# New orders for all engines, earlier x loads, and a relu on ScalarE in place of a min on VectorE, in a recurrent layer with routed experts

## The chip, the core and the metric

The kernel runs on one core of a Trainium2 chip. A core has five engines with instruction queues of their own: TensorE (PE, matrix products), VectorE (DVE), ScalarE (ACT), GpSimd (POOL), and SyncE (SP), which here only issues DMAs. They run side by side and wait for one another through semaphores. The metric is the device time of one execution in microseconds (us); lower is better.

## What is computed

x is 2 sequences of 2048 tokens with 128 features. The layer is a recurrence over tokens (RWKV) with its gated second half, a layer norm, and then a router that sends each token to one of 8 experts, at most 512 tokens each. Cut to what matters:

```python
h = layer_norm(x)                       # ln1
k, v, r = mix(h) @ w_tk, mix(h) @ w_tv, sigmoid(mix(h) @ w_tr)
# scan over the tokens, per channel, state (aa, bb, pp):
#   p = max(pp, u + k); e1 = exp(pp - p); e2 = exp(u + k - p)
#   y = (e1 * aa + e2 * v) / (e1 + e2);  pp2 = max(pp + w, w + k) + log(bb2) ...
x1 = x + r * y
h2 = layer_norm(x1)                     # ln2
x2 = x1 + sigmoid(mix(h2) @ w_cr) * (square(relu(mix(h2) @ w_ck)) @ w_cv)
x3 = layernorm(x + x2)
idx = argmax(softmax(x3 @ wg)); place = count of earlier tokens with the same idx
y = gate * (gelu(x3 @ w1[idx] + b1) @ w2[idx] + b2)   # only if place < 512, else 0
out = layernorm(x3 + y)
```

## The kernel before

The 4096 tokens go in 8 chunks of 512 (0 to 3 are the first sequence, 4 to 7 the second). Each chunk passes through a chain of stages on four engines. Then come the experts: the tokens have been written into a table `disp` in device memory, grouped by expert, and are read back, multiplied and scattered to the output.

What sets the order is a table `ORDER` with one string per engine. An entry such as `m1:2` is stage m1 of chunk 2; each engine runs its string from left to right, and each stage begins with the semaphore waits that it needs. So a stage whose input is late holds up everything behind it on its engine. The stages, in the order in which a chunk meets them:

- **ln1** (DVE, L651, statistics of four 128-token tiles), **ln1m** (DVE, L657, mean and variance; POOL, L365 to L384, reciprocal root and normalised `xn`; PE, transposes into `ps_ta`; ACT, L495, `hT`).
- **kmm, vmm, rmm** (PE, L1058 and L1059): k into `ps_k`, v and r into the same bank `ps_vr`, one after the other; ACT copies v out (L525) and takes tanh of r (L532).
- **m1** (DVE, L716, first scan, a running maximum), **m2** (L724), **m3** (DVE, L730 and L731, min and max with 0; ACT, L501 and L502, two exponentials), **s** (DVE, L740, second scan; ACT, L507, logarithm, before which a table of functions is loaded).
- **d1** (DVE, L746, `LS`), **d2** (DVE, L755, `AB = min(LS, 0)`; ACT, L515 to L518: exp(-LS), exp of the min, tanh), **bv** (L762), **aa** (L771, third scan), **df, yq, yy, ry** (L780 to L802), `ry` transposed on PE into `ps_tb`.
- **x1** (DVE, L811), **x1s** and **x1m** (L651, L657: statistics of x1; then POOL normalises `x2n`, PE transposes it, ACT makes `h2T` and `cx`, L560 and L566), **xx** (POOL, L414, x + x1).
- **ck** (DVE, L829; PE, L1110, half of the hidden layer), **kk1** (the other half), ACT relu and square (L577, L580), **cr** (PE, L1123; ACT, L594), **cv** (PE, L1134, 32 passes into `ps_cv`).
- **p2** (DVE, L873), **zz, zs, zm** (L880, L651, L657; POOL, rstd), **x3** (DVE, L908; PE transposes; ACT, L601), **lg** (PE, L1147), the router on DVE **r0 to r4, rc, ri, oh** (L923 to L969) with the ranks on PE (L1158 to L1162, stage `oh`), and **r4** on POOL: four indirect DMAs (L433) that scatter the chunk's rows to `disp`.
- **hot** (PE, L1172): products that nobody reads, put in to keep PE's clock up. **wh** (ACT) and **wl** (DVE, L837) split the experts' weights into two parts.

POOL's string interleaves ln1m, x1m, xx, zm and the scatters r4. SP issues, in this order: x of chunks 0 and 1 and the weights, x of chunk 2 (L297), eight fills of `disp` (L308), x of chunks 3 to 7 (L297), the experts' w2. After the eighth chunk's third scan it loads w1; when all scatters have landed it reads `disp` back (L324), and the expert stage starts. The scan stages of chunk c need those of chunk c - 1, and most buffers are double, so chunk c waits for chunk c - 2 to leave them.

## Time and profile before

| what | before |
|---|---|
| time, median of 3 runs | 275.6 us (275.33, 275.6, 278.92) |
| the profiled execution's own time | 273.08 us |
| its span in the profile | 271.3 us |
| PE busy | 229.1 us (84%) |
| DVE busy | 203.2 us (75%) |
| ACT busy | 159.8 us (59%) |
| POOL busy | 176.9 us (65%) |
| mean granted clock of PE | 0.949 |

The span in 40 slices of 6.8 us each. A digit is the busy share of a slice in tenths (9 is 90% or more), PEclk is the clock granted to PE in tenths of full speed (1.0 is 2.4 GHz, 0.5 is 1.2 GHz):

```profile
PE   5888698969999799999979899869899999998000
DVE  3769979987999979999966597863226777768940
ACT  2186676778999779999932866037464444443000
POOL 5450969699996756778965888577001677777650
PEclk9999979999999999999968999999999999999755
DMA  7999400000000000101481001011694011011010
```

The first 28 slices (to about 191 us) are the eight chunks, the rest is the expert stage. A PE that shows as busy is not PE at its peak, since matrix products overlap and their ends are modelled.

### The profile page before, as it was taken

To read this page: it belongs to the slowest core of one execution; us is meant where nothing else is said; L and a number is where in the kernel's file an instruction comes from. 1 tells how busy PE (TensorE), PEld (TensorE's weight loads), DVE (VectorE), ACT (ScalarE), POOL (GpSimd) and SP (SyncE) were. 2 spreads that over 40 slices of the span, in tenths; PEclk is the share of its full clock that TensorE was granted. 3 is DMA by queue.
4 is the path that set the end of the run, shared out by engine and by line. 5 is a ranking of instruction groups with operands and counts; after the bars stand their busy time and mean duration, and the time that the engine had idled before them with its cause. 6 is when DMAs were issued, how large, how long until landed. Compare 5 with 4: busy or idle time off the path is not lost.

```text
span 271.3 us, 4455 instructions
## 1 busy us (share of the span) xinstructions
PE 229.1 (84%) x1350; PEld 173.9 (64%) x1350; DVE 203.2 (75%) x735; ACT 159.8 (59%) x267; POOL 176.9 (65%) x236
## 2 busy tenths in 40 slices
PE   5888698969999799999979899869899999998000
...
DVE  3769979987999979999966597863226777768940
ACT  2186676778999779999932866037464444443000
POOL 5450969699996756778965888577001677777650
PEclk9999979999999999999968999999999999999755
DMA  7999400000000000101481001011694011011010
GB/s 193 255 211 290 107 0 1 1 2 1 0 0 2 0 1 2 39 0 33 138 260 40 2 27 36 16 41 34 178 323 131 22 38 38 32 39 32 30 39 9
DMA packets 26600, 17.94 MB, mean 66 GB/s; under 512 B 2311, under 2 KB 24347, under 8 KB 26576
## 3 DMA queue, kind: packets, MB, share of 16 engines
...
q0 software_dynamic: 2048, 3.67, 4.0%
...
q10 hardware_dynamic: 144, 0.02, 0.1%
...
## 4 chain that ended last, share of the span: by engine, by line
PE 42%; POOL 20%; DVE 16%; issue 8%; DMA 5%; SPq 5%; ACT 1%; POOLq 0%; DVEq 0%
PE ps_cv L1134 7%; POOL x2n L384 7%; PE ps_cv L1194 5%; PE ps_cr L1194 4%; POOL rs L366 4%; POOL disp L433 4%; DVE st L651 3%; PE ps_h L1110 3%; SPq L308 3%; DMA x_raw<-in_x_dram 3%; PE ps_tb L1053 3%; PE ps_ta L1053 3%; POOL lnw L365 2%; PE ps_h L1172 2%; PE ps_vr L1058 2%
## 5 line engine op out<-in xcount | busy, mean ns | idle before, releaser
L433 POOL DMA_INDIRECT disp<-rows,sidx x32 | 34.6, 1081 | 12.9 <-issue 8.4
L366 POOL TENSOR_TENSOR rs<-lnw,mhalf 128x4 f32<-128x4 f32 x30 | 33.2, 1108 | 2.5
L1134 PE MATMUL ps_cv<-wcv_sb,kk 128*128 128x128 f32 x256 | 31.9, 286 | 0.0
L1134 PEld LDWEIGHTS ps_cv<-wcv_sb,kk 128*128 128x128 f32 x256 | 31.4, 203 | 0.5 <-issue 0.5
L1110 PE MATMUL ps_h<-cx,wck_sb 128*128 128x512 f32 x64 | 30.6, 600 | 0.0
L365 POOL TENSOR_SCALAR lnw<-mv 128x4 f32<-128x4 f32 x30 | 11.3, 377 | 27.8 <-DVE mv L657 26.4
L636 ACT ACTIVATE kk<-ps_h,vcol 128x512 f32<-128x512 f32 x16 | 11.0, 688 | 25.6 <-PE ps_h L1219 25.4
L384 POOL TENSOR_SCALAR x2n<-x,rs,nmr 128x128 f32<-128x128 f32 x32 | 24.0, 762 | 0.9
L454 POOL DMA_INDIRECT out_dram<-xn,tid x18 | 18.1, 1003 | 8.9 <-DVE xn L1020 5.0
L376 POOL TENSOR_SCALAR nmr<-mv 128x4 f32<-128x4 f32 x15 | 7.5, 497 | 24.1 <-DVE mv L657 24.1
L577 ACT ACTIVATE kk<-ps_h 128x512 f32<-128x512 f32 x32 | 17.9, 590 | 3.1 <-PE ps_h L1110 3.0
L1110 PEld LDWEIGHTS ps_h<-cx,wck_sb 128*128 128x128 f32 x64 | 11.2, 190 | 10.5 <-issue 9.4
L384 POOL TENSOR_SCALAR xn<-x_raw,rs,nmr 128x128 f32<-128x128 f32 x28 | 17.3, 633 | 0.8
L454 POOL DMA_INDIRECT out_dram<-x2n,tid x14 | 14.0, 1000 | 5.7 <-issue 3.1
L1058 PE MATMUL ps_vr<-hT,wm_sb 128*128 128x512 f32 x32 | 17.3, 625 | 0.0
L1172 PEld LDWEIGHTS ps_h<-ident 128*128 128x128 f32 x136 | 16.0, 192 | 1.9 <-issue 1.9
L580 ACT ACTIVATE kk<-kk 128x1024 f32<-128x1024 f32 x16 | 16.9, 1057 | 0.5
L1059 PE MATMUL ps_vr<-hT,wm_sb 128*128 128x512 f32 x32 | 17.2, 621 | 0.0
L1194 PEld LDWEIGHTS ps_cv<-w_sb,kk 128*128 128x128 f32 x144 | 16.7, 192 | 0.8 <-ACT kk L636 0.5
L1194 PE MATMUL ps_cv<-w_sb,kk 128*128 128x128 f32 x144 | 17.0, 276 | 0.1
L1172 PE MATMUL ps_h<-ident 128*128 128x128 f32 x136 | 16.5, 276 | 0.0
L651 DVE BATCH_NORM_STATS2 st<-z 128x6 f32<-128x128 f32 x64 | 14.0, 279 | 0.3
...
## 6 DMA issues: line engine op xcount, KB each, us to landing
...
disp<-rows,sidx POOLq DMA_INDIRECT x32, 2.3
```

Source lines behind the costliest of these rows:

```text
L366: last = g.tensor_tensor(dst, w, mhalf[:, 0:w.shape[1]], ALU.pow)
L384: last = g.tensor_scalar(dst(j), src(j), rs[:, k, p, j:j + 1], nmr[:, k, p, 1, j:j + 1], ALU.mult, ALU.add)
L433: g.indirect_dma_start(out=disp[:, :], out_offset=bass.IndirectOffsetOnAxis(ap=sidx[p][:, j:j + 1], axis=0), in_=rows[:, t0[c] + j, :], in ...
L454: g.indirect_dma_start(out=out_rows, out_offset=bass.IndirectOffsetOnAxis(ap=tid[:, e, j0 + j:j0 + j + 1], axis=0), in_=eo[u % NEO][:, j, ...
L577: a.activation(kk[p][:, f, 0:ntok[c]], ps_h[f % 2][:, 0:ntok[c]], ACT.Relu).then_inc(s("relu"), 1)
L651: last = v.bn_stats(st[k][i % 2][:, j, :], src(j))
L1058: t_.matmul(dst[:, 0:ntok[c]], wm_sb[:, r, 0, :], hT[c % 2][:, 1:ntok[c] + 1], start=True, stop=False)
L1059: t_.matmul(dst[:, 0:ntok[c]], wm_sb[:, r, 1, :], hT[c % 2][:, 0:ntok[c]], start=False, stop=True)\
L1110: t_.matmul(ps_h[f % 2][:, 0:ntok[c]], wck_sb[:, f * P:(f + 1) * P], cx[c % 2][:, 0:ntok[c]], start=True, stop=True).then_inc(s("hmm"), 1)
L1134: last = t_.matmul(ps_cv[:, j * C:(j + 1) * C], kk[p][:, f, j * TILE:(j + 1) * TILE], wcv_sb[:, f, :], start=(f == 0), stop=(f == FB - 1))
L1172: t_.matmul(ps_h[0][:, 0:P], ident[:, :], ident[:, :], start=True, stop=True)
L1194: last = t_.matmul([ps_cv, ps_cr][u % 2][:, j * C:(j + 1) * C], kk[p][:, f, t], w2_sb[:, e, f, :], start=(f == 0), stop=(f == FB - 1))
```

## The change

Three things, all in one edit. First, new strings in `ORDER` for DVE, PE, ACT and POOL. Second, SP issues the loads of x for chunks 3 to 7 right behind that of chunk 2, and the eight fills of `disp` after them. Third, `D2_ON = "AAAAAAAA"`: in every chunk DVE's `min(LS, 0)` (d2) is left out, and ACT takes relu(-LS) in its place and then exp of the negative of that, which is the same number. A second switch, `M3_ON`, is there too, but stands at "D" for all chunks and changes nothing but the form of a wait count. (x2a, x3a and x2d are empty stages in both kernels.)

```diff
@@ ORDER
-    dve="""x2d:0 ln1:0 ln1m:0 ln1:1 n1:0 ln1m:1 ln1:2 m1:0 m2:0 m3:0 n1:1 ln1m:2 s:0 m1:1 ln1:3 m2:1 d1:0 d2:0
+    dve="""ln1:0 ln1m:0 n1:0 ln1:1 ln1m:1 ln1:2 ln1m:2 ln1:3 m1:0 m2:0 m3:0 s:0 ln1:4 ln1m:3 m1:1 d1:0 m2:1
...
@@ sync: loads ahead of the fills
-            load(2)
+            for c in range(2, NCH):
+                load(c)
             sp.wait_ge(s("fillset"), 2)
             for e in range(E):
                 sp.dma_start(disp_t[e], fill[:, :, :]).then_inc(s("disp_fill"), 16)
-            for c in range(3, NCH):
-                load(c)
...
@@ scalar: delta(c)
+                if D2_ON[c] == "A":
+                    a.activation(AB[p][:, 0, 0:n], LS[p][:, 0:n], ACT.Relu, scale=-1.0).then_inc(s("abneg"), 1)
                 a.activation(AB[p][:, 1, 0:n], LS[p][:, 0:n], ACT.Exp, scale=-1.0)
-                act.wait_ge(s("abin"), c + 1)
-                a.activation(AB[p][:, 0, 0:n], AB[p][:, 0, 0:n], ACT.Exp).then_inc(s("abexp"), 1)
+                if D2_ON[c] == "A":
+                    act.wait_ge(s("abneg"), D2_ON[:c + 1].count("A"))
+                    a.activation(AB[p][:, 0, 0:n], AB[p][:, 0, 0:n], ACT.Exp, scale=-1.0).then_inc(s("abexp"), 1)
...
@@ vector: d2(c)
+                if D2_ON[c] == "A":
+                    return
                 dve.wait_ge(s("delta"), deltas(c))
                 v.tensor_scalar(AB[p][:, 0, 0:n], LS[p][:, 0:n], 0.0, None, ALU.min).then_inc(s("abin"), 1)
```

What follows shows the strings as instructions at three places. On VectorE, the program's beginning, before the change, from the first mean and variance to the first scan (`st` statistics, `mv` mean and variance, `wm_sb` mixed weights, `xn` normalised x, `Mx` the first scan's result; the buffer numbers are those of the tiles):

```order
L657 BN_AGGR mv10<-st0_0 128x2 x4
L651 BN_STATS st0_1<-x_raw 128x6 x4
...
L693 TENSOR_SCALAR xn0<-x_raw,mv10,rs 128x128 x4
...
L657 BN_AGGR mv11<-st0_1 128x2 x4
L651 BN_STATS st0_0<-x_raw 128x6 x4
L703 MEMSET Mx0 128x1
L716 SCALAR_TENSOR_TENSOR Mx0<-vcol,ps_k 128x512
```

And now:

```order
L676 BN_AGGR mv10<-st0_0 128x2 x4
...
L712 TENSOR_SCALAR xn0<-x_raw,mv10,rs 128x128 x4
...
L670 BN_STATS st0_1<-x_raw 128x6 x4
L676 BN_AGGR mv11<-st0_1 128x2 x4
L670 BN_STATS st0_0<-x_raw 128x6 x4
L676 BN_AGGR mv10<-st0_0 128x2 x4
L670 BN_STATS st0_1<-x_raw 128x6 x4
L722 MEMSET Mx0 128x1
L735 SCALAR_TENSOR_TENSOR Mx0<-vcol,ps_k 128x512
```

The statistics of chunk 1 moved behind the first normalisation, and the mean of chunk 2 and the statistics of chunk 3 moved ahead of the first scan.

On VectorE, much later, where chunk 3 is routed and chunk 7 leaves the recurrence; before (`x` from `ps_tb` is x1 of chunk 7, `sm`, `loc`, `ohr`, `rows` are stage r2 of chunk 3, which needs the ranks from PE). x1 of chunk 7 stands ahead of these rows, behind the mean of chunk 4:

```order
L908 TENSOR_SCALAR rows<-z,mv,rs 128x128 x4
L945 TENSOR_REDUCE sm<-ex 128x4
L947 TENSOR_TENSOR loc<-ps_cr,oh 128x32
L948 TENSOR_REDUCE ohr<-oh 128x8
L951 RECIPROCAL rows<-sm 128x4
L953 TENSOR_REDUCE loc<-loc 128x4
L651 BN_STATS st_1<-x 128x6 x4
L829 SCALAR_TENSOR_TENSOR cx<-h2T,vcol,cx 128x512
L837 TENSOR_TENSOR w1lo_sb<-EF,w1hi_sb 128x512
L873 SCALAR_TENSOR_TENSOR z<-thc,ps_cv 128x512
```

And now:

```order
L933 TENSOR_SCALAR rows<-z,mv,rs 128x128 x4
L970 TENSOR_REDUCE sm<-ex 128x4
L972 TENSOR_TENSOR loc<-ps_cr,oh 128x32
L973 TENSOR_REDUCE ohr<-oh 128x8
L976 RECIPROCAL rows<-sm 128x4
L978 TENSOR_REDUCE loc<-loc 128x4
L836 SCALAR_TENSOR_TENSOR x<-ps_tb,x_raw 128x512
L670 BN_STATS st_1<-x 128x6 x4
L676 BN_AGGR mv<-st_1 128x2 x4
```

x1 of chunk 7 now comes right behind the ranks of chunk 3, with its statistics and mean at once after it; the mixing `ck:6` (L829) and the split of weights no longer stand between. On PE the string reads here, before, `x3:3 x1m:6 lg:3 ry:7 cv:5 oh:3 x3:4 cr:6 ck:6`, and now `x3:3 rmm:7 x1m:6 lg:3 cv:5 oh:3 ry:7 ck:6 x3:4`: the transposes `ry:7` went behind `cv:5`, and `rmm:7`, which stood nine stages ahead of `x1m:6`, now stands right before it.

On GpSimd, the end of the chunk phase, before (L365 and L366 are the reciprocal root of a zm stage, `disp<-rows,sidx` the scatters, four to a chunk):

```order
L433 DMA disp<-rows,sidx 4096x130 x4
L365 TENSOR_SCALAR lnw<-mv 128x4
L366 TENSOR_TENSOR rs<-lnw,mhalf 128x4
L433 DMA disp<-rows,sidx 4096x130 x4
L365 TENSOR_SCALAR lnw<-mv 128x4
L366 TENSOR_TENSOR rs<-lnw,mhalf 128x4
L433 DMA disp<-rows,sidx 4096x130 x12
```

And now:

```order
L436 DMA disp<-rows,sidx 4096x130 x4
L417 TENSOR_TENSOR x_raw<-x_raw,x 128x512
L368 TENSOR_SCALAR lnw<-mv 128x4
L369 TENSOR_TENSOR rs<-lnw,mhalf 128x4
L436 DMA disp<-rows,sidx 4096x130 x8
L368 TENSOR_SCALAR lnw<-mv 128x4
L369 TENSOR_TENSOR rs<-lnw,mhalf 128x4
L436 DMA disp<-rows,sidx 4096x130 x8
```

Behind the last reciprocal root, that of chunk 7, stood the scatters of chunks 5, 6 and 7; now those of chunk 5 stand ahead of it. On PE the last group of idle products, `hot:7`, moved from the string's end to ahead of the transposes `x3:7`.

## Rows read from the trace of the kernel before

**Rows 1.** Timeline of the start: SP's loads, VectorE's idle time in brackets, GpSimd's wait

```profile
4.36 3.96 SPq L308 DMA_DIRECT2D disp<-fill  x3
...
13.26 4.29 SPq L297 DMA_DIRECT2D x_raw<-in_x_dram  x3
...
20.55 0.87 DVE L651 BATCH_NORM_STATS2 st<-x_raw 128x6 f32<-128x128 f32 x4 [1.56 <-DMA x_raw<-in_x_dram]
...
26.92 0.55 POOL L376 TENSOR_SCALAR nmr<-mv 128x4 f32<-128x4 f32 x1 [7.30 <-DVE mv L657]
...
62.49 0.69 DVE L811 SCALAR_TENSOR_TENSOR x<-ps_tb,x_raw 128x512 f32<-128x512 f32 x1 [2.25 <-PE ps_tb L1053]
```

**Rows 2.** Busy us in stages: PE, PEld, DVE, ACT, POOL, then PE clock, DMA share, GB/s

```profile
0.00:10.00 10.00, 6.69 (x36) 6.45 (x36) 5.54 (x34) 1.85 (x3) 3.53 (x17) 1.00 0.85 228
10.00:62.49 52.49, 44.38 (x190) 26.55 (x191) 43.35 (x123) 35.62 (x55) 36.66 (x56) 0.97 0.44 94
60.00:75.00 15.00, 15.00 (x83) 10.32 (x81) 12.55 (x41) 12.34 (x21) 14.05 (x24) 1.00 0.00 2
75.00:90.00 15.00, 15.00 (x90) 10.86 (x88) 14.72 (x38) 14.69 (x24) 12.10 (x19) 1.00 0.00 1
...
120.00:135.00 15.00, 15.00 (x105) 11.91 (x104) 14.88 (x50) 14.10 (x23) 13.42 (x17) 1.00 0.22 64
```

**Rows 3.** Groups by line and shape: busy us, mean ns; then two rows of VectorE's timeline

```profile
L755 DVE TENSOR_SCALAR AB<-LS 128x512 f32<-128x512 f32 x8 | 3.5, 439 | 0.1
...
L517 ACT ACTIVATE AB<-AB 128x512 f32<-128x512 f32 x8 | 5.0, 622 | 0.2 <-DVE AB L755 0.2
...
22.83 0.43 DVE L755 TENSOR_SCALAR AB<-LS 128x512 f32<-128x512 f32 x1
23.17 0.87 DVE L651 BATCH_NORM_STATS2 st<-x_raw 128x6 f32<-128x128 f32 x4
```

**Rows 4.** Timeline of GpSimd: x1m:5, scatters of chunk 1, x1m:6; and an undisturbed normalisation

```profile
17.86 1.76 POOL L384 TENSOR_SCALAR xn<-x_raw,rs,nmr 128x128 f32<-128x128 f32 x4
...
116.58 0.20 POOL L376 TENSOR_SCALAR nmr<-mv 128x4 f32<-128x4 f32 x1 [1.99 <-DVE mv L657]
...
123.55 1.31 POOL L433 DMA_INDIRECT disp<-rows,sidx  x1 [0.17 <-issue]
...
133.11 4.17 POOL L384 TENSOR_SCALAR x2n<-x,rs,nmr 128x128 f32<-128x128 f32 x4
```

**Rows 5.** TensorE by stretch: busy us and granted clock; then one transpose and two cv stages

```profile
58.00:60.00 2.00, 0.35 (x3) 1.00 0.00 0
...
36.00:38.00 2.00, 2.00 (x4) 0.50 0.00 0
...
138.00:140.00 2.00, 2.00 (x12) 0.50 1.06 367
...
137.33 0.80 PE L1053 MATMUL ps_ta<-ident,x2n 128*128 128x128 f32 x4 [1.98 <-POOL x2n L384]
...
62.46 3.57 PE ps_cv L1134 x32
...
140.58 5.51 PE ps_cv L1134 x32
```

**Rows 6.** Timeline of VectorE and GpSimd at the end of the chunk phase; chain of the last scatter

```profile
146.24 0.19 DVE L947 TENSOR_TENSOR loc<-ps_cr,oh 128x32 f32<-128x32 f32 x1 [2.66 <-PE ps_cr L1162]
...
149.47 0.38 DVE L657 BATCH_NORM_AGGREGATE mv<-st 128x2 f32<-128x6 f32 x4
...
170.44 0.69 DVE L873 SCALAR_TENSOR_TENSOR z<-thc,ps_cv 128x512 f32<-128x512 f32 x1 [1.79 <-issue]
...
173.27 0.19 POOL L365 TENSOR_SCALAR lnw<-mv 128x4 f32<-128x4 f32 x1 [2.31 <-DVE mv L657]
...
174.81 1.36 POOL L433 DMA_INDIRECT disp<-rows,sidx  x1 [0.20 <-issue]
...
189.26 2.19 DMA disp<-rows,sidx
```

More of the change, by code:

```diff
@@ L27 @@
 X3_ON = "DDDDDDDD"
+M3_ON = "DDDDDDDD"
+D2_ON = "AAAAAAAA"
 DROP_ON_DVE = 2
@@ new lines @@
+    r3:3 p2:5 zz:5 zs:5 zm:5 r4:3 r0:4 wl:0 x3:5 r1:4 rc:4 ri:4 ck:7 oh:4 wl:1 p2:6 r2:4 zz:6 zs:6 zm:6
+    r3:4 r4:4 r0:5 r1:5 rc:5 x2d:4 ri:5 oh:5 r2:5 x3:6 wl:2 r3:5 wl:3 r4:5 p2:7 r0:6 r1:6 rc:6 x2d:5
+    zz:7 zs:7 ri:6 x2d:6 zm:7 oh:6 wl:4 wl:5 r2:6 x3:7 r3:6 r4:6 wl:6 wl:7 r0:7 r1:7 rc:7 ri:7 oh:7 r2:7
+    r3:7 r4:7 x2d:7""",
+    pe="""ln1m:0 kmm:0 vmm:0 ln1m:1 kmm:1 rmm:0 hot:0 ln1m:2 vmm:1 hot:1 kmm:2 rmm:1 hot:2 ry:0 ln1m:3 vmm:2
+    rmm:2 kmm:3 hot:3 hot:4 x1m:0 hot:5 vmm:3 ln1m:4 ck:0 ry:1 rmm:3 kmm:4 kk1:0 cr:0 vmm:4 cv:0 x1m:1
@@ new lines @@
+    rmm:4 ln1m:5 ry:2 cr:1 ck:1 kmm:5 kk1:1 ln1m:6 vmm:5 kmm:6 ry:3 x1m:2 cv:1 x3:0 ck:2 cr:2 rmm:5 lg:0
+    ln1m:7 kk1:2 kmm:7 ry:4 x1m:3 cv:2 vmm:6 oh:0 ck:3 cr:3 kk1:3 x3:1 rmm:6 ry:5 lg:1 vmm:7 x1m:4 cv:3
+    oh:1 ck:4 cr:4 x3:2 kk1:4 x1m:5 lg:2 cv:4 ry:6 ck:5 oh:2 cr:5 kk1:5 x3:3 rmm:7 x1m:6 lg:3 cv:5 oh:3
+    ry:7 ck:6 x3:4 kk1:6 cr:6 x1m:7 lg:4 cv:6 oh:4 x3:5 ck:7 lg:5 kk1:7 oh:5 cr:7 x3:6 cv:7 lg:6 hot:6
+    oh:6 hot:7 x3:7 lg:7 oh:7""",
+    act="""x2a:0 ln1m:0 ln1m:1 m3:0 vmm:0 s:0 rmm:0 d2:0 vmm:1 ln1m:2 m3:1 s:1 rmm:1 d2:1 x3a:0 x2a:1 vmm:2
```

71 lines of the change are left out of this document (38 added, 33 removed).

## The prediction

> **What bounds the kernel now.** I read the busy time by stage first. Up to 62.5 us no engine is full: VectorE is busy 43.35 of 52.49 us, so it idles 9.1 us [rows 2]. From 60 to 135 us TensorE, VectorE and ScalarE are all close to full: 15.0, 14.72 and 14.69 of 15 us between 75 and 90, and 15.0, 14.88 and 14.10 between 120 and 135 [rows 2]. There no single engine is the bound; an engine that gets ahead soon waits for another. Then the timeline of the start: what VectorE and GpSimd wait for is data. The load of chunk 3 is issued at 13.26, behind eight fills that begin at 4.36, and VectorE waits 1.56 us for it at 20.55. The mean of chunk 3 comes at 26.5, so GpSimd has stood idle for 7.30 us when it starts to normalise it at 26.92 [rows 1]. After 135 us a chain is left over. GpSimd finishes x2n of chunk 6 at 137.3 (133.11 + 4.17) [rows 4]; TensorE waited 1.98 us for it and then runs at half clock [rows 5]; VectorE waits 2.66 us for the ranks of chunk 3 while the statistics of chunk 7's x1 stand behind them, so their mean begins at 149.47; cv of chunk 7 ends at 170.4; and twelve scatters in a row, from 174.81, end with the one at 189.26 [rows 6]. What follows that scatter, the 80 us of the expert stage, has the same instructions in both kernels.
>
> So the question is how much earlier the last scatter is issued. I walked the new order by hand: every stage starts when its engine is free and its input is there, with the durations of before from start to start. The text gives the landmarks of that walk.
>
> **The start, about 4.1 us gained.** The fills hold 2.1 MB. Without them, chunk 3's x has 1.84 MB ahead of it and in it, which at the 228 GB/s of the first 10 us [rows 2] takes 8.1 us from 1.3 us on, plus some us of latency: I put its landing at 11 us, bounded by 9.7 (when chunk 2's, issued just ahead, was already there) and by the 20.5 of before. VectorE reads it at 11.35, in the time before the first scan at 12.5, and chunks 4 and 5 are there when their turn comes. What is late next: the statistics of chunk 1 now come behind the first normalisation, so its mean comes 0.45 us later, its hT too, and ScalarE does that hT ahead of the exponentials of chunk 0; VectorE then waits 2.0 us for them. In the walk VectorE idles 4.0 us up to x1 of chunk 2, where before it idles 9.1, of which about 1 us is small gaps that stay: 4.1 us gained. TensorE is then ahead by more than that in work done, since xn of chunk 3 no longer comes late.
>
> **The relu, 1.0 us gained by then, about nothing later.** The min takes 439 ns, of which 0.34 us passes until the next instruction starts (22.83 to 23.17) [rows 3]: eight times 0.34 is 2.7 us off VectorE, 1.0 for the three chunks up to that point. The relu's price has no row of its own. The nearest is the exp on the same tile, 622 ns, 0.54 from start to start [rows 3], so 4.3 us more on ScalarE. The bounds are nothing, if it hides behind waits, and 8 x 0.62 = 5.0 us, if all of it is on the path. It sits ahead of both exponentials, so bv's input comes 0.54 us later in each chunk; ScalarE has 15.0 - 12.34 = 2.7 us of idle time left between 60 and 75, but 0.3 between 75 and 90 [rows 2]. I take the lead to be neither raised nor lowered by it after 62 us: what VectorE saves, ScalarE asks for. The Trainium skill (ScalarE: Activation LUTs, rules for kernel authors) says to put relu, max and min on VectorE and not on ScalarE. Per instruction this trace agrees, 439 against 622 ns [rows 3]; by that rule alone this part would be a loss.
>
> **The middle, lead down to about 3.5 us.** At x1 of chunk 2 the lead is 5.1 us. The walk brings the mean of chunk 5's x1 to 112.7, against 116.5 before [rows 4]: 3.8 us. There the order on GpSimd decides. It took 7.0 us for x1m:5 (116.58 to 123.55), then 5.3 for four scatters, 1.4 for a reciprocal root and 7.0 for x1m:6, 20.7 in all [rows 4]; now xx of chunk 5, 1.3 us, comes in ahead of x1m:6. The last normalisation should run faster, since VectorE runs out of work at about 133: four tiles take 1.76 us undisturbed and 4.17 here [rows 4]; I take 1 us off. That gives 112.7 + 20.7 + 1.3 - 1.0 = 133.7, against 137.3: 3.6 us. The Trainium skill (SBUF, section on who interferes with whom) says that a VectorE instruction with two SBUF inputs blocks a GpSimd one that reads SBUF; the two durations fit that.
>
> **The join, 1.7 us gained.** From x2n:6 to the mean of chunk 7's x1 it took 149.5 - 137.3 = 12.2 us. Now: transposes 0.8, logits of chunk 3 1.5, cv:5 5.5 (TensorE waits some 3 us for x2n:6, so I keep the half clock), ranks and ry:7 0.7, then x1, statistics and mean 1.8 to the start of the latter at about +10.5. With full clock cv would take 3.57 in place of 5.51 [rows 5], 1.9 us more gained. Lead 5.3 us. From there to the end of cv:7 I find no stage that moves onto or off the path: 20.4 us in both.
>
> **The end, 1.5 us gained.** Before, the reciprocal root of chunk 7 is at 173.27 and twelve scatters of 1.28 us follow it [rows 6]. Now cv:7 ends at 165.1 and p2 to zm end at about 168.5. The scatters of chunk 5 run from 163.9 to 169.0, so the root waits 0.5 us and ends at 170.3; x3 of chunk 7 ends at 171.5 and holds the index of chunk 6 until 172.0; its scatters take until 177.3. hot:7 (about 3.7 us on TensorE) now stands ahead of the transposes of chunk 7 and delays them by 2 us, so the last index is ready at 178.1 and the last scatter ends at 183.4, against 190.2. Lead 6.8 us.
>
> **Sum.** 4.1 + 1.0 - 1.5 + 1.7 + 1.5 = 6.8 us. A walk sees each wait at its shortest, so I take 6.0. The profiled execution took 273.08 us, which gives 267.1; the median of the runs lies 2.5 us above it, 275.6, which gives 269.6.
>
> **Rivals.** (a) The lead is lost in the middle. Three engines are nearly full from 60 to 135 us and ScalarE gets 2.7 us more for the five chunks there; if it becomes the bound, x1m:5 comes no earlier than before and only join and end remain, 3.2 us less what hot:7 and xx cost: 273.5. For it: 14.69 of 15 [rows 2]; against it: ScalarE was idle for 2.7 us just before. (b) The loads do not come earlier than VectorE asks for them, or the 2.0 us wait grows: 4.1 us less, 273.7. I join it with (a). (c) TensorE's clock, the case that ends slower. It is 0.5 at 36 to 38 and at 138 to 140, the latter just behind the wait of 1.98 us, while it held through the 1.65 idle us of 58 to 60 [rows 5]. The walk has gaps of 2.4 us before x1m:5 and 3 us before x1m:6, and, since hot:7 no longer follows the last ranks, a gap of some 2 us before the expert stage. If it falls at the first and the last too, cv:4 and what is around it cost 2 to 3 us, and the first expert and a half at half clock 6 us or more: over 8 us in all, 278. From three falls on it decides; one alone leaves the forecast faster. (d) More is kept: the clock holds at x1m:6 and GpSimd runs undisturbed there, 1.9 and 2.4 us more: 265.3.
>
> **Chances.** Forecast (267.5 to 272) 0.48; (a) and (b) 0.24; (d) 0.17; (c) 0.09; something else 0.02. A difference of 2% is 5.5 us, about what a measurement of this kernel can tell from no change; faster by that is below 270.1. That takes in (d) and somewhat over half of the forecast: 0.45. Slower by 2% is (c) alone, 0.08. The range leaves out (c) and the far ends: 264.5 to 275.5.
>
> **What would show each step.** Chunk 3's statistics on VectorE before the first scan, without a DMA wait; GpSimd normalising chunk 3 before 24 us in place of 30.7; x1 of chunk 2 with cv:0, bv:3 and aa:3 already done; eight relus near 0.6 us and no min on L755's place; x1m:5 on GpSimd starting near 113; x2n:6 done near 134; no wait of the statistics of chunk 7 behind the ranks; only eight scatters behind the last root; the last scatter issued near 182. It is wrong if ScalarE has no idle time from 60 to 135 us, or if the granted clock is 0.5 in the first part of the expert stage.

## The result, and the profile after

| kernel | median us | runs | span and time of the profiled run |
|---|---|---|---|
| before | 275.47 | 275.12 to 278.92 (4) | 271.3, 273.08 |
| after | 263.87 | 263.12 to 264.42 (4) | 262.4, 264.15 |

The changed kernel is faster: ratio 0.959, interval [0.955, 0.963]. That is 11.6 us where 6.0 were forecast, and 5.7 us under the predicted 269.6, below the low end of the range. In the profiled spans the gain is 8.9 us. The ratios in this text leave out runs more than 1.5% above the fastest of their kernel, and beside the experiments this holds for 46 of the 71 runs of the kernel before, so there the medians of all runs come first and the ratio behind them.

Busy time by stage of the changed kernel, the stages of [rows 2] (the second ends at x1 of chunk 2, now at 63.80):

```profile
0.00:10.00 10.00, 6.17 (x37) 5.79 (x38) 5.00 (x28) 2.47 (x4) 3.43 (x16) 1.00 0.84 232
10.00:63.80 53.80, 50.93 (x239) 32.05 (x238) 49.83 (x139) 43.55 (x69) 44.00 (x65) 0.97 0.43 91
60.00:75.00 15.00, 14.88 (x66) 8.67 (x65) 14.82 (x38) 12.49 (x19) 10.99 (x17) 1.00 0.00 0
75.00:90.00 15.00, 13.74 (x79) 9.56 (x77) 14.86 (x39) 14.52 (x24) 12.29 (x18) 1.00 0.00 1
...
120.00:135.00 15.00, 14.62 (x100) 11.40 (x100) 12.18 (x51) 10.81 (x20) 13.19 (x18) 1.00 0.34 103
```

VectorE idles 53.80 - 49.83 = 4.0 us up to x1 of chunk 2, where it was 9.1, and TensorE is busy for 50.93 us there, where it was 44.38 [rows 2]. From 120 to 135 us the engines have idle time again: VectorE 2.8 us, ScalarE 4.2 and TensorE 0.4, where VectorE had 0.1, ScalarE 0.9 and TensorE none.

The landmarks of the walk, from the timelines of the changed kernel: statistics of chunk 3 and its normalisation, x1 of chunk 2, GpSimd's x1m:5 and x1m:6, TensorE at x1m:6 and at cv of chunk 5, the mean of chunk 7's x1, the logits of chunk 6 behind cv of chunk 7, the first scatter of chunk 6 and the last scatter, TensorE at the experts' first transposes:

```profile
11.60 0.84 DVE L670 BATCH_NORM_STATS2 st<-x_raw 128x6 f32<-128x128 f32 x4
...
21.28 2.38 POOL L387 TENSOR_SCALAR xn<-x_raw,rs,nmr 128x128 f32<-128x128 f32 x4
...
63.80 0.68 DVE L836 SCALAR_TENSOR_TENSOR x<-ps_tb,x_raw 128x512 f32<-128x512 f32 x1
...
114.07 0.19 POOL L379 TENSOR_SCALAR nmr<-mv 128x4 f32<-128x4 f32 x1
...
129.73 2.63 POOL L387 TENSOR_SCALAR x2n<-x,rs,nmr 128x128 f32<-128x128 f32 x4
...
131.63 1.02 PE L1084 MATMUL ps_vr<-hT,wm_sb 128*128 128x512 f32 x2
132.49 0.60 PE L1078 MATMUL ps_ta<-ident,x2n 128*128 128x128 f32 x4
132.93 0.96 PE L1172 MATMUL ps_cr<-wg_sb,x3T 128*128 128x8 f32 x8
133.74 3.82 PE L1159 MATMUL ps_cv<-wcv_sb,kk 128*128 128x128 f32 x32
...
140.35 0.38 DVE L676 BATCH_NORM_AGGREGATE mv<-st 128x2 f32<-128x6 f32 x4
...
162.40 0.96 PE L1172 MATMUL ps_cr<-wg_sb,x3T 128*128 128x8 f32 x8
...
170.83 1.29 POOL L436 DMA_INDIRECT disp<-rows,sidx  x1 [2.42 <-DVE sidx L994]
...
180.11 0.97 POOL L436 DMA_INDIRECT disp<-rows,sidx  x1 [0.30 <-issue]
...
185.33 0.63 PE L1078 MATMUL ps_ta<-ident,x_raw 128*128 128x128 f32 x4 [1.33 <-DMA x_raw<-disp]
```

Against [rows 1], [rows 4] and [rows 6]: the wait for chunk 3's load is gone, x1m:5 is 2.5 us earlier, x2n of chunk 6 ends at 132.36 instead of 137.28 (4.9 us), the mean of chunk 7's x1 begins 9.1 us earlier, and the last scatter is issued 9.15 us earlier. TensorE had a wait of 1.98 us and a half clock at x1m:6 [rows 5]. Now the product rmm of chunk 7 (to 132.5) stands right in front, there is no wait, and the clock is 1.00. cv of chunk 5 takes 3.8 us; read from the same kind of row (140.37, 5.72) it took 5.7 before.

The granted clock (the third number from the end) at x1m:6 and in two stretches of TensorE at the end:

```profile
133.00:139.00 6.00, 6.00 (x53) 5.51 (x53) 5.01 (x19) 4.28 (x9) 4.90 (x5) 1.00 1.04 338
...
168.00:170.00 2.00, 2.00 (x21) 2.00 (x20) 1.52 (x9) 0.00 (x0) 0.41 (x1) 1.00 0.00 0
170.00:180.00 10.00, 8.13 (x39) 4.70 (x38) 6.70 (x34) 3.75 (x9) 7.12 (x7) 1.00 0.08 26
```

The relu and the exp behind it, by line and shape (mean ns, then idle time before):

```profile
L529 ACT ACTIVATE AB<-LS 128x512 f32<-128x512 f32 x8 | 5.0, 622 | 1.4 <-DVE LS L769 1.4
L530 ACT ACTIVATE AB<-LS 128x512 f32<-128x512 f32 x8 | 4.9, 617 | 0.0
```

The relu costs what the exp on the same tile cost, 622 ns.

### The profile page after: what moved, and what is told of

It is laid out like the page before. It is cut to its first block, busy times and chain, and to the rows that moved or that the text cites. A ratio compares the mean times of both kernels' runs of the same rounds, so it can differ in the third digit from the quotient of the medians.

```text
span 262.4 us, 4455 instructions
## 1 busy us (share of the span) xinstructions
PE 225.3 (86%) x1350; PEld 169.3 (65%) x1350; DVE 202.5 (77%) x727; ACT 162.9 (62%) x275; POOL 175.2 (67%) x236
## 4 chain that ended last, share of the span: by engine, by line
PE 24%; POOL 13%; DVE 11%; issue 7%; DMA 2%; ACT 1%; POOLq 0%; SPq 0%; DVEq 0%
POOL disp L436 6%; PE ps_cv L1219 6%; PE ps_cr L1219 4%; PE ps_cv L1159 3%; POOL x2n L387 2%; POOL rs L369 2%; DVE st L670 2%; PE ps_h L1242 1%; DMA x_raw<-disp 1%; PE ps_h L1244 1%; PE ps_h L1243 1%; PE ps_ta L1078 1%; DVE z L1023 1%; PE ps_tb L1078 1%; PE ps_cr L1172 1%
## 5 line engine op out<-in xcount | busy, mean ns | idle before, releaser
L368 POOL TENSOR_SCALAR lnw<-mv 128x4 f32<-128x4 f32 x30 | 9.1, 302 | 32.9 <-DVE mv L676 31.5
L1159 PE MATMUL ps_cv<-wcv_sb,kk 128*128 128x128 f32 x256 | 30.2, 276 | 0.0
L1159 PEld LDWEIGHTS ps_cv<-wcv_sb,kk 128*128 128x128 f32 x256 | 29.3, 192 | 0.5 <-ACT kk L599 0.2
L387 POOL TENSOR_SCALAR x2n<-x,rs,nmr 128x128 f32<-128x128 f32 x32 | 21.2, 672 | 0.9
L387 POOL TENSOR_SCALAR xn<-x_raw,rs,nmr 128x128 f32<-128x128 f32 x28 | 20.3, 734 | 0.8
L1083 PE MATMUL ps_vr<-hT,wm_sb 128*128 128x512 f32 x32 | 16.9, 608 | 0.7 <-ACT V L544 0.7
L1084 PE MATMUL ps_vr<-hT,wm_sb 128*128 128x512 f32 x32 | 16.3, 592 | 0.0
L417 POOL TENSOR_TENSOR x_raw<-x_raw,x 128x512 f32<-128x512 f32 x8 | 11.3, 1407 | 4.9 <-DVE x L836 4.9
```

The lines of the kernel that those rows point to most:

```text
L387: last = g.tensor_scalar(dst(j), src(j), rs[:, k, p, j:j + 1], nmr[:, k, p, 1, j:j + 1], ALU.mult, ALU.add)
L1083: t_.matmul(dst[:, 0:ntok[c]], wm_sb[:, r, 0, :], hT[c % 2][:, 1:ntok[c] + 1], start=True, stop=False)
L1159: last = t_.matmul(ps_cv[:, j * C:(j + 1) * C], kk[p][:, f, j * TILE:(j + 1) * TILE], wcv_sb[:, f, :], start=(f == 0), stop=(f == FB - 1))
```

## The experiments

The experiments were measured in six groups, each with the kernel before beside it: its medians are 275.5, 275.0, 276.9, 276.4, 278.0 and 277.2, its single runs 270.1 to 283.0. The changed kernel's 263.9 is from the result above and 264.1 from the fourth group, so a difference from it is one between groups. Most experiments have four runs.

### The three parts apart

**The early loads alone**, in the orders of before:

```diff
-            load(2)
+            for c in range(2, NCH):
+                load(c)
             sp.wait_ge(s("fillset"), 2)
...
-            for c in range(3, NCH):
-                load(c)
```

> The kernel before with one edit: x of chunks 3 to 7 is loaded ahead of the fills; all orders and VectorE's min stay. Theory A (the orders decide, the load only makes them possible): VectorE loses its 1.56 us wait for chunk 3, but the mean of chunk 3 stands behind aa:0 in the old string (26.48 us), so GpSimd starts chunk 3 no earlier than about 25; gain 0 to 2 us, 273.5 to 275.5. Rival B (late data alone held up the start): GpSimd starts chunk 3 early and 4 us or more are gained, 271.5.

Measured: 273.39 (269.59 to 275.52, 10 runs) against 275.53, ratio 0.989 [0.983, 0.996].

**The relu alone**, in the orders of before and with the late loads:

```diff
+                if D2_ON[c] == "A":
+                    a.activation(AB[p][:, 0, 0:n], LS[p][:, 0:n], ACT.Relu, scale=-1.0).then_inc(s("abneg"), 1)
```

> The kernel before with one edit: relu on ScalarE in place of VectorE's min in all chunks, old orders and old loads. Theory A (what VectorE saves, ScalarE asks for): within 1.5 us of before, 274 to 277. Rival B (VectorE is the bound): 2.7 us faster, 272.8. Rival C (ScalarE is the bound from 60 to 135 us): 3 to 4 us slower, 279.

Measured: 277.17 (272.20 to 278.07, 4 runs) against 275.53. With runs this far apart that does not tell the relu from no change.

**The changed kernel with the late loads** (the first diff reversed):

> The changed kernel with the loads of chunks 3 to 7 back behind the fills, new orders and relu kept. Theory A: VectorE's string now has the statistics of chunk 3 ahead of the first scan, so the first scan waits for the load at about 20.5 in place of 12.4 us, and the whole chunk phase starts some 8 us later: 270 to 273. Rival B (early work is not on the path, later stages take up the slack): under 3 us slower than the changed kernel, below 267.

Measured: 274.08 (272.52 to 276.99, 10 runs) against 275.53, ratio 1.012 [1.007, 1.018]: no better than the kernel before, and 10.2 us more than the changed one. In its timeline VectorE stands at the statistics of chunk 3, which the new order puts ahead of the first scan:

```profile
22.07 0.87 DVE L671 BATCH_NORM_STATS2 st<-x_raw 128x6 f32<-128x128 f32 x4 [10.40 <-DMA x_raw<-in_x_dram]
22.86 1.22 DVE L736 TENSOR_TENSOR_SCAN Mx<-vcol,ps_k 128x512 f32<-128x512 f32 x1
```

The lag behind the changed kernel is 9.5 us at x1 of chunk 2 (73.33 instead of 63.80), 9.8 at x1 of chunk 7 (148.42 instead of 138.65) and 9.8 at the last scatter (189.89 instead of 180.11). So what is lost at the start is lost at the end: nothing between 20 and 180 us takes it up. (The profile is of the longest run, 277.0 us; the 3 us more by which its span is longer stand behind the last scatter, where the clock fell from 196 to 203.)

**The changed kernel with the min on VectorE**:

```diff
-D2_ON = "AAAAAAAA"
+D2_ON = "DDDDDDDD"
```

and, in VectorE's string, each d2 right behind its d1.

> The changed kernel with VectorE's min again in place of ScalarE's relu; each min stands right behind d1 of its chunk. Theory A (a trade of no worth): within 1.5 us of the changed kernel's 263.9. Rival B (the relu is a large part of the gain because VectorE has no idle time from 60 to 127 us): 2.5 to 4 us slower, 266.5 to 268. Rival C (ScalarE was the bound): 1.5 to 3 us faster.

Measured: 267.21 (265.90 to 269.42, 4 runs), ratio 0.967 [0.960, 0.975]. The relu is worth some 3.3 us here. At scan 1 of chunk 7 the kernel is 1.8 us behind the changed one (91.88 against 90.05), at x1 of chunk 5 it is 3.8 behind (110.05 against 106.27), and at the last scatter 4.0. In between TensorE waits 2.26 us for VectorE and then runs at half clock:

```profile
91.85 1.11 PE L1078 MATMUL ps_tb<-ident,Y 128*128 128x128 f32 x4 [2.26 <-DVE Y L827]
...
92.00:95.00 3.00, 3.00 (x15) 3.00 (x16) 2.93 (x6) 1.87 (x5) 0.00 (x0) 0.50 0.00 0
```

In the changed kernel the wait at that place is 1.3 us, and the clock holds. This profile is of the slowest of the four runs, so not every run need have that fall.

**Relu and early loads, orders of before**:

> The orders of before, with the relu on ScalarE and the early loads. So far, against 275.5 of before: early loads alone 273.4 (-2.1), the relu alone 277.2 (+1.7). Theory (the relu pays only where ScalarE is not the one that is waited for, which the new orders see to): the two add up, 275.1 (273.5 to 276.5), so nearly all of the 11.6 us is in the orders and what they make of the other two. Rival (the relu was dear only because of the late loads): with the loads early it saves VectorE its 2.7 us here too, 271 to 272.

Measured: 273.72 (270.38 to 279.05, 4 runs) against 275.02, ratio 1.002 [0.977, 1.027]. Between the two theories, and its runs lie too far apart to choose. With the rest it makes a table of medians:

| | min, late loads | min, early | relu, late | relu, early |
|---|---|---|---|---|
| orders of before | 275.5 | 273.4 | 277.2 | 273.7 |
| new orders | not run | 267.2 | 274.1 | 263.9 |

The early loads are worth 2.1 us with the old orders and 10.2 with the new, which were laid out for them. With the loads early, the new orders are worth 6.2 us with the min and 9.8 with the relu: most of the gain. The relu in the old orders is not settled: 1.6 us dearer with the late loads and 0.3 with the early ones, with runs that lie 6 to 9 us apart.

### The clock

**Before, with the gap ahead of x1m:6 filled** by 16 dummy products (`WARM = {6: 16}`):

```diff
             def x1s(c):
+                if c in WARM:
+                    freed(pe, "x1m", c, *ta_users)
+                    for _ in range(WARM[c]):
+                        t_.matmul(ps_ta[:, 0:P], ident[:, :], ident[:, :], start=True, stop=True)
                 pe.wait_ge(*x2n_done(c))
```

> The kernel before with one addition: 16 dummy matmuls of 128x128 into a free PSUM tile while TensorE waits for x2n of chunk 6. They fill the 1.98 us gap at 135.3. Theory (the gap brings the half clock that stretches cv of chunk 5 from 3.57 to 5.51 us): no half clock behind 138 us, the transposes of chunk 6 start within 0.2 us of before, cv takes 3.6, and the front part ends 1.5 to 2 us earlier: 273.5 to 274. Rival (cv:5 is not on the path, or the clock falls all the same): 275.5.

Measured: 273.93 (272.39 to 276.50, 4 runs) against 275.02, ratio 1.009 [0.995, 1.022]. The time does not tell it from no change; the profile does. Timeline of TensorE, the granted clock behind it, and the mean of chunk 7's x1:

```profile
135.53 3.74 PE L1100 MATMUL ps_ta<-ident 128*128 128x128 f32 x32
139.11 0.60 PE L1054 MATMUL ps_ta<-ident,x2n 128*128 128x128 f32 x4
...
138.00:140.00 2.00, 2.00 (x21) 2.00 (x20) 0.62 (x6) 0.00 (x0) 1.83 (x3) 1.00 1.05 378
140.00:142.00 2.00, 2.00 (x20) 2.00 (x20) 0.94 (x4) 0.00 (x0) 0.25 (x1) 1.00 0.75 195
...
147.94 0.37 DVE L658 BATCH_NORM_AGGREGATE mv<-st 128x2 f32<-128x6 f32 x4
```

x1 of chunk 7 starts at 141.03, 0.4 us later than before, and its mean at 147.94, 1.5 us earlier. The clock is 1.00 there, cv of chunk 5 takes 3.7 us, and so does not hold up what stands behind it. The 16 fillers were too many, 3.74 us for a gap of 2: the transposes start at 139.11, 1.8 us later than before. From them to the mean it is 8.8 us, where it was 12.1, so full clock is worth 3.3 us at this place, of which the fillers took half back. Behind that the clock fell once more, at 179 to 182.

**Before, four gaps filled, far too much**: `WARM = {2: 16, 4: 12, 6: 16}` and `HOT[3] = 24`.

> The kernel before with dummy matmuls in four of TensorE's gaps: 18 more behind xn's wait of chunk 3 (gap of 2.6 us at 31.7), 16 at x1m of chunk 2 (2.1 us at 57.5), 12 at chunk 4 (1.6 us at 90.5), 16 at chunk 6 (2.0 us at 135.3). Nothing else is changed. Theory (the runs of before lie 2.5 us above its profiled one because in ordinary runs the clock falls at more of these gaps, as the profile of the kernel with the relu alone shows: five falls, 276.0): the median falls to 269.5 to 271.5 and the runs lie within some 2 us of each other, where those of before spread over 8.6. Rival (the offset has another cause): 273.5 to 274, no more than the filling at chunk 6 alone gives, with the spread of before.

Measured: 282.95 (282.43 to 284.52, 4 runs), ratio 1.045 [1.035, 1.055]. The sizes and two of the places were off. One filler takes 0.23 us and not half of that, since the profile counts two records for each. And the gaps at 57.5 and 90.5 belong to x1m of chunks 1 and 3, so the fillers at chunks 2 and 4 stood where TensorE had no gap; they took 3.84 and 2.84 us. The last scatter came 8.6 us later. It shows one thing: TensorE is on the path in the middle, where it is 15.0 of 15 us busy and where 6.7 us of fillers had no gap to stand in.

**The same with the right sizes and places**: `WARM = {1: 7, 3: 5, 6: 7}` and `HOT[3] = 14`.

> The kernel before with dummy matmuls of 128x128 in four of TensorE's gaps, of the size that the two earlier runs show they need (24 of them took 5.52 us, so one takes 0.23): 8 more ahead of xn of chunk 3 (gap 2.56 us), 7 at x1m of chunk 1 (2.1 us), 5 at chunk 3 (1.6 us), 7 at chunk 6 (1.98 us). Theory (ordinary runs of before are 2.5 us above its profiled run because the clock falls at more of its gaps): the level falls to 270 to 272, that is what the cv at full clock gives (1.9) and the falls that no longer come, and the runs lie within 3 us. Rival (the offset has another cause): 273.5, with the spread of before, 270 to 279. A third: falls are brought by other, shorter gaps as well, and the spread stays while the level falls by 1 to 2.

Measured: 273.98 (272.58 to 276.66, 10 runs), where the kernel before beside it is 276.87 (273.51 to 282.90, 13 runs), ratio 0.998 [0.992, 1.004]. The median falls by 2.9 us and the spread from 9.4 to 4.1; against the lower eight runs of before, which the ratio compares, nothing is gained. So the fillers take away the long runs and do not better the others. That is between the theory and the rival. What is left of the spread has another part: in its profile VectorE waits 4.67 us for chunk 3's late load, where the profile of before has 1.56 [rows 1].

The profile has the cleanest reading of x1m:6, since its fillers (1.73 us) end before x2n is there, which a wait of 0.42 us shows:

```profile
23.20 0.87 DVE L652 BATCH_NORM_STATS2 st<-x_raw 128x6 f32<-128x128 f32 x4 [4.67 <-DMA x_raw<-in_x_dram]
...
136.43 4.17 POOL L385 TENSOR_SCALAR x2n<-x,rs,nmr 128x128 f32<-128x128 f32 x4
...
140.65 0.66 PE L1054 MATMUL ps_ta<-ident,x2n 128*128 128x128 f32 x4 [0.42 <-POOL x2n L385]
...
149.54 0.37 DVE L658 BATCH_NORM_AGGREGATE mv<-st 128x2 f32<-128x6 f32 x4
```

From the end of x2n (140.60) to the mean it takes 8.9 us at full clock, in the order of before, against 12.2 with the half clock. In all four profiles of the old order without a filler at this place (before, early loads, relu, both) the clock fell there, between 136 and 143 us; in all three with a filler it held.

The mean granted clock of each run of the kernel before, over all 71 of them in the six groups, goes with its time:

| mean clock | runs | mean time us |
|---|---|---|
| 0.956 and more | 9 | 271.5 |
| 0.950 to 0.955 | 11 | 274.2 |
| 0.940 to 0.949 | 26 | 276.4 |
| 0.930 to 0.939 | 17 | 279.0 |
| under 0.930 | 8 | 281.3 |

The correlation of time and clock is -0.90, and within each of the six groups it lies between -0.78 and -0.97, so it is not made by differences between the groups. The kernel before has five waits of TensorE of 1.3 to 2.6 us between 25 and 137 us. In its profiled run the clock fell behind two of them; in that of the kernel with relu and early loads (279.05 us, clock 0.929) it fell at five places:

```profile
32.00:37.00 5.00, 4.00 (x12) 2.80 (x13) 2.55 (x12) 4.06 (x8) 2.16 (x3) 0.66 0.00 0
60.00:64.00 4.00, 4.00 (x13) 2.27 (x12) 0.39 (x1) 1.24 (x3) 3.81 (x8) 0.57 0.02 4
94.00:98.00 4.00, 4.00 (x9) 2.08 (x10) 2.90 (x12) 1.62 (x3) 2.32 (x3) 0.57 0.00 0
142.00:149.00 7.00, 7.00 (x36) 7.00 (x36) 3.20 (x17) 1.71 (x4) 4.15 (x6) 0.51 0.49 156
183.00:190.00 7.00, 5.82 (x33) 5.73 (x33) 4.82 (x28) 2.58 (x6) 5.38 (x6) 0.51 0.13 41
```

**The changed kernel once more**:

> The changed kernel, unaltered, measured again beside the next two and with a second profile, since the kernel before came out between 275.0 and 276.9 in the calls so far. Theory (its level hangs on where the clock falls, and it has only short gaps on TensorE): 263.5 to 264.7, runs within 2 us of each other, one or no half-clock stretch in the profile. Rival (the first measurement was a lucky one): 266 or a spread of 4 us or more.

Measured: 264.10 (263.15 to 266.18, 4 runs) against 276.44 (270.80 to 282.97, 8 runs), ratio 0.974 [0.963, 0.984]. The level and the narrow spread stand. The size of the gain hangs on the runs of the kernel before that it is read against: 11.6 and 12.3 us by the medians, 7.7 by the fastest runs here (270.80 and 263.15). In this profile the clock held at the start and fell once at 185 to 189; in the first it fell once at 16 to 19, which made the kernel 1.0 us later from there to the last scatter (180.11 against 179.13). TensorE's waits in both are at most 1.4 us behind the start.

**The changed kernel with rmm:7 where it stood before**:

```diff
-kk1:4 x1m:5
+kk1:4 rmm:7 x1m:5
...
-x3:3 rmm:7 x1m:6
+x3:3 x1m:6
```

> The changed kernel with the product rmm of chunk 7 (1.9 us on TensorE) taken from in front of x1m of chunk 6 and put where it stood before, in front of x1m of chunk 5. Theory (this product, which fills TensorE's wait for x2n of chunk 6, is why the clock held there): a gap of 1.5 to 2 us opens ahead of the transposes of x2n:6; if the clock falls behind it, cv of chunk 5 takes 5.5 in place of 3.7, and the time is 265.5 to 267; if the gap stays at 1.5 us and the clock holds, only the 1.5 us or so by which x1m:5 is held up remain, 264 to 265. Rival (GpSimd's x2n:6 alone sets that place): 263.9.

Measured: 266.27 (264.71 to 268.52, 4 runs), 2.2 to 2.4 us more. The wait ahead of x1m:6 is back, but shorter than expected:

```profile
132.85 0.66 PE L1078 MATMUL ps_ta<-ident,x2n 128*128 128x128 f32 x4 [1.28 <-POOL x2n L387]
...
133.00:139.00 6.00, 5.98 (x54) 5.67 (x54) 4.59 (x17) 4.88 (x10) 4.82 (x6) 1.00 0.99 326
```

The clock held behind 1.28 us in this profile. x1 of chunk 7 starts 1.5 us later than in the second profile of the changed kernel, in which the clock held at the start as it did here (139.13 against 137.67), and so does the last scatter (180.60 against 179.13). So the place of rmm:7 is worth 1.5 us as work done during a wait, and the fall that it could prevent was not seen here. This profile has its fall at 174 to 181, behind a wait of 1.2 us.

### The end

**The root of chunk 7 ahead of the scatters of chunk 5**, as before:

```diff
-    r4:4 r4:5 zm:7 r4:6 r4:7
+    r4:4 zm:7 r4:5 r4:6 r4:7
```

> The changed kernel with the root of chunk 7 back ahead of the four scatters of chunk 5 on GpSimd, as before. GpSimd then does the root at about 165.5 to 166.5 and twelve scatters of 1.28 us behind it, so the last one ends near 182 in place of 181.1. If the end of the front part is bound by GpSimd's row of scatters, the time is 265.0 (264.5 to 266). Rival: the scatters of chunk 6 wait for their index and not for the row (2.42 us idle before them in the changed kernel, released by VectorE, which writes x3 of chunk 7 first), and the earlier root brings x3 and that index forward: 263.9 or some tenths less.

Measured: 269.12 (267.23 to 270.38, 4 runs), 5.3 us more, where 1.1 were expected. GpSimd now stands idle for 4.8 us until the mean of chunk 7 is there, with the scatters of chunk 5 behind it, so the last scatter is issued 2.9 us later, at 183.00. The experts' first transposes then wait 4.3 us, and the clock falls behind that:

```profile
184.00:186.00 2.00, 0.03 (x1) 0.00 (x0) 0.72 (x4) 2.00 (x7) 0.00 (x0) 1.00 0.07 21
186.00:188.00 2.00, 0.00 (x0) 0.00 (x0) 0.15 (x1) 0.02 (x1) 0.00 (x0) 0.66 0.84 220
188.00:196.00 8.00, 7.04 (x20) 5.54 (x21) 1.54 (x4) 3.26 (x5) 0.00 (x0) 0.50 1.15 308
```

From the last scatter to the end of the span it is 85.6 us, where the changed kernel has 82.3: this half clock over the first expert costs 3.3 us.

**hot:7 back behind the last ranks**:

```diff
-    oh:6 hot:7 x3:7 lg:7 oh:7
+    oh:6 x3:7 lg:7 oh:7 hot:7
```

> The changed kernel with the 16 dummy matmuls hot:7 (3.8 us on TensorE) back behind the last ranks, as before. The transposes of x3 of chunk 7 then start at 169.6 in place of 170.7 and its index is ready at 174.2 in place of 175.3. Theory (the row of eight scatters from 170.83 on binds the end, which no index of chunk 7 holds up): 263.9, no change within 0.5 us. Rival (the delay by hot:7, which the prediction put at 2 us, is on the path): 262.3 to 262.8. Third (without hot:7 the clock holds less well over 163 to 170): half clock there or in the first expert, 265 or more.

Measured: 268.24 (267.17 to 269.24, 4 runs), 4.4 us more: the third theory. Now TensorE has a wait of 2.49 us ahead of x3 of chunk 7, and what comes behind it, hot:7 and the dummies ahead of the experts among it, starts at half clock. The last scatter, though, is only 0.5 us later:

```profile
168.00:170.00 2.00, 0.20 (x1) 0.21 (x2) 1.35 (x7) 0.00 (x0) 0.59 (x1) 0.95 0.00 0
170.00:180.00 10.00, 8.13 (x41) 7.64 (x41) 6.88 (x35) 3.27 (x8) 6.82 (x7) 0.50 0.09 26
...
180.60 0.97 POOL L436 DMA_INDIRECT disp<-rows,sidx  x1 [0.30 <-issue]
...
180.96 9.61 PE L1204 MATMUL ps_h<-wck_sb,ident 128*128 128x512 f32 x22
190.40 0.60 PE L1078 MATMUL ps_ta<-ident,x_raw 128*128 128x128 f32 x4
```

The dummies run until 190.4 and hold up the experts' first transposes, which in the changed kernel start at 185.3. That is 5.1 us, as much as the whole span is longer (267.5 against 262.4), and it splits up. hot:7 starts behind the ranks at 174.81; with the 3.7 us that it takes at full clock and the 9.7 of the dummies behind it TensorE would be free at 188.2, while the experts' rows would be there 5.2 us behind the last scatter as in the changed kernel, at 185.8. So 0.5 us is the scatter, 2.4 us is the place of hot:7, which now stands in front of the experts with no wait there to fill, and 2.2 us is half clock. No run leaves hot:7 out altogether.

**The index of chunk 6 ahead of x3 of chunk 7, and hot:7 last**:

```diff
-r2:6 x3:7 r3:6 r4:6
+r2:6 r3:6 r4:6 x3:7
```

and the diff of hot:7 above.

> The changed kernel with the index of chunk 6 (r3:6 r4:6 on VectorE) ahead of x3 of chunk 7, and hot:7 last on TensorE. The index of chunk 6 is then there at 168.2 in place of 170.0, so its scatters follow the root at 168.5 without the wait of 2.42 us; x3:7 comes 0.5 us later, its index at 174.7, and the last scatter ends at 174.9 + 3.8 + 1.0 = 179.7 in place of 181.1. Theory (that wait is the bound of the end): 262.5 (262 to 263). Rival (the path goes through x3 of chunk 7 alone): 263.9 or, with x3 later, 264.4. Clock: the gap ahead of the experts stays at some 1.3 us in both, so no fall is expected.

Measured: 267.04 (266.65 to 267.92, 4 runs). The wait of 2.5 us ahead of x3 of chunk 7 is the same as in the run above, the half clock shorter (171 to 177, there 170 to 180). What the index is worth does not show: the last scatter comes at 178.26, but the dummies hold TensorE until 188.2.

**xx of chunk 5 behind x1m of chunk 6**, in the changed kernel:

> The changed kernel with xx of chunk 5 (1.3 us on GpSimd) behind x1m of chunk 6 instead of ahead of it. x2n of chunk 6 is then ready 1.3 us earlier, at 131.1. Theory (TensorE is busy without a gap from 119 to 143 us, so x2n:6 is not waited for): no gain, 263.9 within 0.5 us. Rival (the chain over x2n of chunk 6, as the prediction walked it, sets the end): 262.6.

Measured: 264.66 (263.76 to 265.27, 4 runs). No gain: GpSimd's x2n:6 does not set that place any more.

**Both orders, hot:7 left in front, and then with 12 dummies in place of 16** (`HOT[7] = 12`):

> The changed kernel with xx of chunk 5 behind x1m of chunk 6, and with the index of chunk 6 ahead of x3 of chunk 7 on VectorE, but hot:7 left ahead of the transposes of x3:7, where it fills the gap of 2.5 us that let the clock fall when it was moved (267.0 and 268.2). Theory (the end of the changed kernel is bound by the wait of 2.42 us for the index of chunk 6, and then by the index of chunk 7): the scatters of chunk 6 start at 168.5, the last scatter ends at 180.3 in place of 181.1, no half clock from 167 to 180: 263.0 (262.6 to 263.7). Rival (some other gap opens and the clock falls): 265 or more.

> The kernel of e13 (index of chunk 6 ahead of x3 of chunk 7, xx of chunk 5 behind x1m of chunk 6) with 12 instead of 16 dummy matmuls in hot:7. They then end near 169.8 instead of 170.7, just when x3 of chunk 7 is there. Theory (what binds the end there is the index of chunk 7, for which GpSimd waited 2.12 us, and hot:7 is 0.9 us too long for the gap that it fills): the last scatter comes 0.9 us earlier and the clock still holds, 263.2 to 263.7. Rival (any gap left on TensorE there lets the clock fall, as without hot:7): 265.5 or more.

Measured: 264.38 (263.66 to 265.76, 4 runs) and 262.92 (262.62 to 264.26, 6 runs). In the first the wait for the index of chunk 6 is gone, no time is gained, and an almost equal wait stands at the index of chunk 7:

```profile
176.68 0.98 POOL L436 DMA_INDIRECT disp<-rows,sidx  x1 [2.12 <-DVE sidx L994]
```

In the second it is 1.23 us, and the last scatter is 1.7 us earlier (178.85 against 180.59). Of that 0.8 stood already at the root of chunk 7, since the clock had fallen at 16 us in the first profile and not in the second. So hot:7 did hold up the last index, and four dummies less give some 1 us. The clock fell at 172 to 175 in the second profile all the same.

**A filler ahead of kmm:1**: three dummies at TensorE's wait of 0.87 us at the start, and **both last edits together**.

```diff
-ln1m:1 kmm:1 rmm:0 hot:0        HOT[0] = 6
+ln1m:1 hot:0 kmm:1 rmm:0        HOT[0] = 3
```

> The changed kernel with hot:0 cut to 3 dummy matmuls and moved ahead of the first product of chunk 1 (kmm:1), where TensorE waits 0.87 us for ScalarE; the half clock of 16 to 20 us in the profile of the changed kernel follows that wait. Theory (that fall costs the 1.0 to 1.7 us which the stages of 16 to 20 us are longer by): 263 to 263.5. Rival (the start has slack on TensorE, or the clock falls elsewhere instead, as in the second profile of the same kernel, where it held at 16 us and fell at 185): 264.0, no difference.

> Both of the last edits together: e16_hot7_12 (262.9, its last scatter at 178.85 in place of 180.11) and e17_hot0_early (263.2, no fall at 16 us, its stages some 1.0 us earlier). Theory (the two act at different places and add up): 262.0 (261.5 to 262.6). Rival (one fall of the clock stays in each run, wherever the activity dips next, so that the start's microsecond is given back): 262.9.

Measured: 263.24 (263.03 to 265.03, 6 runs) and 262.90 (262.73 to 264.17, 6 runs). They do not add up. In the profile of the first the clock holds at 16 us and falls at 174; in that of the second it holds at 16 and falls twice later, at 145 and at 173, behind waits of 1.2 us. None of the thirteen profiles in the new orders is without a fall between 10 and 190 us: where it is kept away from one place, it shows at another. 262.9 is the fastest median of the study, 1 us below the changed kernel; the last three (262.9, 263.2, 262.9) cannot be told apart.

## Why the prediction was wrong

The direction was right, the size was not: 269.6 was forecast, 6.0 us faster than 275.6, and 263.9 was measured. Two steps failed most. The walk kept the half clock at the join, where it did not come. And the 2.5 us between the profiled run and the median of the kernel before were carried over as if they belonged to the measurement. In numbers the 5.7 us are 2.3 for the walk, whose lead at the last scatter was too small, 0.8 for the discount and 2.8 for the step to the median, less some 0.2, since the span gained less than the last scatter.

| | walk | measured |
|---|---|---|
| lead at x2n of chunk 6 | 3.6 | 4.9 |
| lead at the mean of chunk 7's x1 | 5.3 | 9.1 |
| lead at the last scatter | 6.8 | 9.15 |
| lead in the span | 6.8, taken 6.0 | 8.9 |
| median less profiled time | +2.5 | -0.3 |

- **The start was right in its way and somewhat low.** Chunk 3's statistics stand at 11.60 without a wait (the walk had 11.35), and GpSimd normalises chunk 3 from 21.28 on (forecast: before 24). VectorE idles 4.0 us up to x1 of chunk 2 with the small gaps in it, where the walk had 4.0 and about 1 us of small gaps on top: 5.2 us less idle than before, not 4.1. Its wait for the exponentials was 1.6 us and not 2.0. The late-load run shows that such a lead arrives whole at the end.
- **The relu was mis-sized.** "1.0 us gained by then, about nothing later" against 3.3 us in the new orders. VectorE is 14.8 to 14.9 of 15 us busy between 60 and 90, so what is taken off it counts (1.8 us by scan 1 of chunk 7), and behind the wait that this shortens, 1.3 in place of 2.3 us, the clock held (by x1 of chunk 5 the difference is 3.8 us). Its worth is no further term beside the leads in the table but a part of them. It rests on one comparison, of eight runs with four. The Trainium skill (ScalarE: Activation LUTs, rules for kernel authors) puts relu and min on VectorE and not on ScalarE. Per instruction the traces agree (439 against 622 ns), but the new orders are 3.3 us slower with the min on VectorE.
- **The middle was too low by 1.3 us.** x1m:5 came at 114.07 and not at 112.7, so up to there the walk had 1.3 us too much, but the four tiles of x2n took 2.84 and 2.63 us where 7.0 us a stage (4.17 the tiles) was carried over, less 1.0.
- **The join was the term that failed most: 1.7 against 4.2.** "TensorE waits some 3 us for x2n:6, so I keep the half clock" was wrong. x2n:6 came earlier, and rmm of chunk 7, which stood in the new order right in front, filled what was left of the wait, so that there was none and the clock held. (With rmm:7 moved back it held too, behind 1.28 us.) The price set aside was also too low. 1.9 us is what cv alone loses at half clock; transposes, logits and `ry:7` stand on the same path, and with the gap filled in the kernel before the whole way from x2n:6 to the mean took 8.9 us instead of 12.2, so 3.3. The changed kernel needs 8.0. In kind it was rival (d), which had 265.3.
- **The end was too high: 1.5 against about nothing.** What failed is the step ahead of it, "I find no stage that moves onto or off the path": from the mean to the end of cv:7 it took 22.2 us, 1.3 more than before (20.9; the text says 20.4 and reckons with 20.9). From there to the last scatter 1.4 us were gained, near the 1.5 of the walk. The logits of chunk 4 (0.8 us) now stand behind x1m:7, and the ranks of chunk 5 wait 1.2 us for VectorE ahead of cv:7, where before a wait of 0.5 us stood. hot:7 was mis-sized within that: it delays the transposes by 1.1 us and not 2, since it fills a gap of 2.5 us. What moving it gave was left out: behind the ranks, where it stood, it would hold up the experts in the new order and start at half clock, and the kernel is 4.4 us slower.
- **The discount of 0.8** ("a walk sees each wait at its shortest") went the wrong way. The durations carried over held waits and a half clock that the new order does not have.
- **The step from the profile to the median cost 2.8 us**, the largest single piece: "the median of the runs lies 2.5 us above it". That offset is no constant of the measurement. The kernel before has waits behind which the clock falls in some runs and not in others, and its profiled run was one of the better ones. The changed kernel has only waits of up to 1.4 us, and its profiled run is 0.3 us above the median. The mean clock over 71 runs bears that out (the profiled run of before, 273.1 us, is faster than the median of 276.9), and so does the run with four gaps filled, whose median fell by 2.9 us; which part the late load has in it stays open.

The rivals (a), (b) and (c) did not come. For (a), ScalarE was 14.52 of 15 us busy between 75 and 90, no fuller than before (14.69). That (c) is real, but smaller than given, shows in the run with the root of chunk 7 first: half clock over the first expert cost 3.3 us there, where the text had 6 or more.

Open is why the clock falls behind some waits of 1.2 to 1.3 us and not behind others: two profiles of one kernel have the fall at different places. Open is also which of the moves in the new orders earned what; only rmm:7, hot:7, the root of chunk 7, xx of chunk 5 and the index of chunk 6 were tried by themselves.
